# Values and sums of two attention heads spread over four column quarters of TensorE

### What is the reference?

```python
q = q.reshape(b, t, h, dh).transpose(0, 2, 1, 3)          # h = 8, dh = 16, t = 512
...
attn = jnp.einsum('bhqd,bhkd->bhqk', q, k) * scale
attn = jax.nn.softmax(attn, axis=-1)
attn_out = jnp.einsum('bhqk,bhkd->bhqd', attn, v)
attn_out = attn_out.transpose(0, 2, 1, 3).reshape(b, t, d)
outs = []
for e in range(e_cnt):                                     # 4 tiles of 128 rows
    sl = slice(e * n, (e + 1) * n)
    m = d // 2 ** e
    xm = attn_out[:, sl, :m]
    out = jnp.einsum('bnm,om->bno', xm, o_w[:m, :m]) + o_b[:m]
    ...
    outs.append(out + x[:, sl, :])
```

### Which lines change?

For heads 2 and 3, query tile 0 stays in column quarters 2 and 3, and query tile 1 goes to quarters 0 and 1, in `values` and in `sums`: four matmuls of 128 columns where there were two of 256, per step. Their bank regions are then 128 rows by 128 columns instead of 64 by 256, and so are the Ln, the Exp and the quotient of these heads. The projection of tile 1 reads rows 0 to 63 of `attF[1]`, that of tile 0 rows 64 to 127, and the weights of heads 2 and 3 stand in both halves of the rows.

```diff
--- before.py
+++ after.py
@@ -416,17 +416,18 @@
 
 
         HALF_Q = 2 * P
-        value_bank = lambda h: bank[5][:, 0:P * QT[h]] if h < 4 else bank[6][:, 0:P]
-        sum_bank = lambda h: bank[7 if h < 4 else 0][:, 0:P * QT[h]]
+        value_bank = lambda h: bank[5 if h < 4 else 6][:, 0:P]
+        sum_bank = lambda h: bank[7 if h < 4 else 0][:, 0:P]
+        head_tiles = lambda hs: [(h, t, heads[(h + 2 * t) % 4]) for h in hs for t in range(QT[h])]
 
         MOVED = [(slice(0, P), slice(0, P)), (slice(0, 96), slice(P, 2 * P))]
-        upper, whole = slice(64, P), slice(0, P)
+        of_tiles, whole = (slice(64, P), slice(0, 64)), slice(0, P)
 
         LOGS = [[(rows, c, bank[0], rsum[0]) for rows, c in MOVED],
-                [(upper, slice(0, 2 * P), bank[7], rsum[1]), (whole, slice(0, P), bank[0], rsum[2])]]
+                [(whole, slice(0, P), bank[7], rsum[1]), (whole, slice(0, P), bank[0], rsum[2])]]
 
         QUOTIENTS = [[(rows, c, rsum[0], taken, attF[0]) for rows, c in MOVED],
-                     [(upper, slice(0, 2 * P), rsum[1], bank[5], attF[1]), (whole, slice(0, P), rsum[2], bank[6], attF[2])]]
+                     [(whole, slice(0, P), rsum[1], bank[5], attF[1]), (whole, slice(0, P), rsum[2], bank[6], attF[2])]]
         turned_maxima = lambda g: bank[(0, 7)[g]][96:128, 0:64].bitcast(BF16)
         PROB_BANKS = ((1, 2), (3, 4))
 
@@ -857,11 +858,13 @@
                     pe.wait_ge(s("low_keys_summed" if low else "high_keys_summed"), NT - 2)
                     if not low:
                         pe.wait_ge(s("sum_logs"), len(LOGS[0]))
-                    for h in hs:
-                        m = pe.matmul(sum_bank(h)[heads[h % 4]], ones[:], early_sums[:, QCOL[h] - c_0:QCOL[h + 1] - c_0], start=True, stop=False)
+                    for h, t, rows in head_tiles(hs):
+                        c = QCOL[h] + P * t
+                        m = pe.matmul(sum_bank(h)[rows], ones[:], early_sums[:, c - c_0:c - c_0 + P], start=True, stop=False)
                     pe.wait_ge(s("exp_ready"), 2 * (NT + NT - 1) + (1 if low else 2))
-                    for h in hs:
-                        m = pe.matmul(sum_bank(h)[heads[h % 4]], ones[:], pT3[:, NT - 1, QCOL[h]:QCOL[h + 1]], start=False, stop=True)
+                    for h, t, rows in head_tiles(hs):
+                        c = QCOL[h] + P * t
+                        m = pe.matmul(sum_bank(h)[rows], ones[:], pT3[:, NT - 1, c:c + P], start=False, stop=True)
                     m.then_inc(s("sums_made"), 1)
 
                 def values(g, kt):
@@ -878,8 +881,9 @@
                         if kt == 0 and i == 0:
                             pe.wait_ge(s("max_rows_copied"), 2)
                             pe.wait_ge(s("taken"), len(MOVED))
-                        for h in hs:
-                            m = pe.matmul(value_bank(h)[heads[h % 4]], vaug4[:, kt, h, :], pT3[:, kt, QCOL[h]:QCOL[h + 1]], start=kt == 0, stop=kt == NT - 1)
+                        for h, t, rows in head_tiles(hs):
+                            c = QCOL[h] + P * t
+                            m = pe.matmul(value_bank(h)[rows], vaug4[:, kt, h, :], pT3[:, kt, c:c + P], start=kt == 0, stop=kt == NT - 1)
                         if g == 1 and kt == NT - 1 and i == 0:
                             m.then_inc(s("low_values_made"), 1)
                     if kt == NT - 1:
@@ -902,7 +906,7 @@
                 def project_other_heads(t):
                     w = D >> t
                     pe.wait_ge(s("heads_ready"), 2)
-                    m = pe.matmul(projected(t), attF[1][upper, P * t:P * t + P], woG2[upper, 2 * D:2 * D + w], start=False, stop=t == 1)
+                    m = pe.matmul(projected(t), attF[1][of_tiles[t], 0:P], woG2[of_tiles[t], 2 * D:2 * D + w], start=False, stop=t == 1)
                     if t == 0:
                         pe.wait_ge(s("heads_ready"), 3)
                         m = pe.matmul(projected(t), attF[2][:], woG2[:, 3 * D:], start=False, stop=True)
@@ -1616,7 +1620,8 @@
     wo, wo_heads = f["ffn_o_w"].T.reshape(FH, FD, D), np.zeros((P, 4, D), np.float32)
     by_rows = wo_heads.reshape(H, C, 4, D)[:, :FD]
     by_rows[0:4:2, :, 0] = by_rows[1:4:2, :, 1] = wo[0:2]
-    by_rows[2:4, :, 2], by_rows[:, :, 3] = wo[2:4], wo[4:]
+    by_rows[0:2, :, 2] = by_rows[2:4, :, 2] = wo[2:4]
+    by_rows[:, :, 3] = wo[4:]
 
     sums_to_values = (np.arange(P)[:, None] == C * (np.arange(P) // C) + FD + np.arange(P) % FD).astype(np.float32)
     of_head, of_tile = np.zeros((P, FH), np.float32), np.zeros((P, NT), np.float32)
```

### What does the profiler show before the change?

The page is one execution under the profiler, slowest core; times in us unless marked ns, Lnnn a source line. Parts: engine busy times, 40 slices in busy tenths (PEclk is TensorE's granted clock), DMA queues, the critical chain, the costliest instruction groups (busy, mean ns, idle before and its releaser), DMA issues.

```text
span 116.2 us, 4412 instructions; the slowest of 8 cores (114.4 to 116.7 us)
## 1 busy us (share of the span) xinstructions
PE 105.5 (91%) x1844; PEld 65.6 (56%) x1844; DVE 88.9 (77%) x346; ACT 58.8 (51%) x140; POOL 20.0 (17%) x38
## 2 busy tenths in 40 slices
PE   5988989999999999988979998988899897999992
PEld 2456527455454555745646755775586566336771
DVE  1767798999997568679998989888799989322921
ACT  3553217097330316916924973894424342599640
POOL 8107530000344870000000000000009300000000
PEclk9999999999999999999999999999999997699999
DMA  3999989930002100000000112500000000000011
GB/s 97 149 172 268 248 221 411 321 146 6 6 0 62 40 6 0 8 6 3 6 0 0 45 37 60 134 6 3 0 0 6 0 0 0 0 6 0 0 45 45
DMA packets 5492, 7.44 MB, mean 64 GB/s; under 512 B 3473, under 2 KB 4449, under 8 KB 5218
## 3 DMA queue, kind: packets, MB, share of 16 engines
q1 hardware_dynamic: 5328, 7.04, 23.2%
q10 hardware_dynamic: 146, 0.13, 0.4%
HBM read 6.52 MB, written 0.66 MB: 62 GB/s over the span
## 4 chain that ended last, share of the span: by engine, by line
PE 51%; DVE 30%; ACT 8%; issue 6%; POOL 2%; DVEq 0%; ACTq 0%; POOLq 0%
PE psum L503 11%; PE psum L851 4%; PE psum L482 3%; DVE mx_tile L1459 3%; PE psum L882 3%; PE psum L670 2%; PE psum L875 2%; PE psum L747 2%; PE psum L477 2%; PE psum L612 2%; DVE early L1267 2%; PE psum L643 2%; PE psum L661 2%; PE psum L798 2%; DVE prod L327 1%
## 5 line engine op out<-in xcount | busy, mean ns | idle before, releaser
L503 PE MATMUL psum<-onesb 128*128 128x384 bf16 x124 | 26.0, 328 | 0.9 <-ACT early L1073 0.9
L503 PEld LDWEIGHTS psum<-onesb 128*128 128x128 bf16 x124 | 10.6, 97 | 6.3 <-issue 1.0
L1459 DVE TENSOR_REDUCE mx_tile<-psum 128x2 f32<-128x512 f32 (+4 forms) x16 | 10.0, 648 | 0.4 <-PE psum L798 0.3
L1117 ACT ACTIVATE shared<-psum 128x512 f32<-128x512 f32 (+1 forms) x16 | 8.2, 570 | 2.3 <-PE psum L851 2.1
L1187 POOL TENSOR_TENSOR base<-h,fourth 128x512 f32<-128x512 f32 x1 | 1.3, 1267 | 44.2 <-DVE h L1426 44.2
L371 ACT ACT_TABLE_LOAD x6 | 7.7, 1283 | 2.0 <-DVE qk_rest L1196 1.9
L526 PE MATMUL psum<-hT,early 128*128 128x512 f32 (+3 forms) x16 | 7.3, 598 | 0.0
L1005 ACT ACTIVATE WU<-psum 128x128 f32<-128x128 f32 x8 | 2.2, 275 | 10.0 <-PE psum L643 10.0
L747 PE MATMUL psum<-parts,picks 128*96 128x128 bf16 x93 | 6.2, 219 | 0.1
L747 PEld LDWEIGHTS psum<-parts,picks 128*96 128x96 bf16 x93 | 5.8, 123 | 0.5 <-issue 0.3
L798 PE MATMUL psum<-early 96*128 96x128 bf16 (+3 forms) x41 | 5.6, 245 | 0.4 <-DVE mx_tile L1459 0.2
(11 more groups left out here) (273 smaller groups left out, 259.2 us busy)
## 6 DMA issues: line engine op xcount, KB each, us to landing
shared<-in_toep SPq DMA_DIRECT2D x1, 1536.0 KB, 14.7
fourth<-in_fourth SPq DMA_DIRECT2D x1, 1098.0 KB, 18.7
third<-in_third SPq DMA_DIRECT2D x1, 838.0 KB, 16.4
picks<-in_picks SPq DMA_DIRECT2D x1, 576.0 KB, 16.9
early<-in_taps SPq DMA_DIRECT2D x2, 256.0 KB, 7.4
early<-qk_slots SPq DMA_DIRECT2D x2, 192.0 KB, 3.5
picks<-in_picks SPq DMA_DIRECT2D x1, 288.0 KB, 16.9
first<-in_first SPq DMA_DIRECT2D x1, 258.0 KB, 3.4
```

Source lines behind the costliest of these rows:

```text
L503: pe.matmul(bank[to][:, P:], onesb[:, 0:P], onesb[:], start=False, stop=True, skip_group_check=True)
L1117: act.activation(pT3[:, kt, c_0:c_1], bank[b][:, 0:c_1 - c_0], ACT.Exp).then_inc(s("exp_ready"), 1)
L1459: dve.tensor_reduce(mx3[:, t - 1, ns[0]:ns[-1] + 1], bank[MAX_BANKS[i]][:, 0:keys * len(ns)].rearrange("p (m k) -> p m k", k=keys), AX, AL ...
```

### How long did it take before?

| | before |
|---|---|
| time, median of 3 runs | 118.52 us (118.43 to 118.89) |
| the profiled execution: its own time | 119.1 us |
| its span (slowest core, 6) | 116.7 us (the cores 114.4 to 116.7) |
| granted TensorE clock, mean of a core | 0.985 to 1.0 |
| page (span 116.2 us): PE busy | 105.5 us, 91% |
| PEld, DVE, ACT busy | 65.6, 88.9, 58.8 us |

### What was expected?

TensorE was taken to pace the last stretch, with VectorE's running sums as a cap. Terms of 0.42, 0.42 and 0.24 us made 1.08, capped at 0.86 plus 0.21; 0.8 was taken, giving 117.7 us, range 117.3 to 118.3.

### Faster or slower?

Faster: a run takes 1.0% less time than it did.

| | before | after |
|---|---|---|
| time, median | 118.7 us (8 runs of this comparison) | 117.36 us (8 runs) |
| ratio, with its 95% interval | | 0.9899 (0.9864 to 0.9933) |
| spans of the eight cores, profiled run | 114.4 to 116.7 us | 113.4 to 115.3 us |
| the tail: first matmul that moves the sums (L892, after: L896) to the start of the last addition | 8.34 to 8.35 us on all eight cores | 7.21 to 7.22 us on all eight cores |

The kernel got faster by 1.0%, between 0.67% and 1.36%: about 1.2 us of 118.7. The medians contain one or more runs in which a die had a lower clock; the ratios leave those out, and few such runs were left for the experiments, so the experiments are judged by the tail's length, read from each core's chain of waits.

The account below looks back on a forecast made before the run.

Parts of the forecast that it names:

- The step of 0.21 us: Tail on TensorE: each low step of heads 2 and 3, sums or values, should lose 0.21 us.
- The two earliest value steps: First two value steps in the tail: gain only ScalarE's wait of 0.24 us ahead of the last exponentials.
- The cap by VectorE: Ahead of the high sums: VectorE's running sums end at 110.65 us and do not move, so 0.86 us gain at most.
- What stands behind the cap: Behind the high sums' start: a gain of 0.21 us in the last values.
- The sum: Whole tail: terms add to 1.08 us, both bounds allow just over 1 us, and 0.8 us was taken.
- The markdown: From just over 1 us to 0.8 us, since both bounds are met only if every handover is as quick as now.
- The way to the slower side: Sums and last values: 12 added weight-load and matmul pairs, paced by issue, cost 0.05 us each; 119.1 us; chance slower 0.05.

### Why was the prediction right, and which of its terms were mis-sized?

**The main cause.** The kernel is faster by 1.2 us (ratio 0.9899, 0.9864 to 0.9933) because the values and sums of heads 2 and 3 now run in four column quarters of TensorE beside each other, in a tail where TensorE sets the pace. The tail, from the first matmul that moves the first heads' sums to the start of the last addition, took 8.34 us before and 7.21 after, on every core within 0.01 us. A step of values went from 0.77 to 0.57 us. With the same narrow matmuls of heads 2 and 3 left in two quarters that step took 0.79 us and the tail 8.41, so it is the place and not the width that gives the time.

**The step of 0.21 us** was read from the high heads' sums, which already had the new shape: 0.22 us a step where the low ones (heads 2 and 3) took 0.43. Right. The first three value steps gained 0.20 each and the last 0.21; spreading the sums alone, with the values wide, gained 0.42 for two steps. The Trainium skill, "TensorEngine Tiling (Array Packing)", section "Key Properties", says that different tiles can load weights and multiply in parallel; this trace agrees (the 16 pairs of a value step in 0.57 us, against 0.79 with the eight of heads 2 and 3 in two quarters).

**The two earliest value steps** were given 0.24 us together, because ScalarE was taken to be full behind them and its only slack a wait of 0.24. This step missed: they gained 0.40. The slack was no bound. Even ScalarE's last exponentials end 0.40 us sooner in the tail, at 3.73 us (107.29 + 2.06 - 105.62) instead of 4.13 (109.13 + 1.09 - 106.09), for the last four now run in a row in 2.06 us where they stood in two pairs of 1.09 with the wait between them. And TensorE did not wait for them: from the start of the tail to the first sums TensorE took 4.66 us before (106.09 to 110.75) and 4.06 after (105.62 to 109.68), 0.60 less for three value steps, and in both kernels the chain of waits stays on TensorE all through that stretch.

**The cap by VectorE** was forecast as 0.86 us ahead of the high sums, by a running sum that would not move. The running sum did not: from the start of the tail it is ready at 110.65 - 106.09 = 4.56 us before and 110.18 - 105.62 = 4.56 after. In the chain the high sums start at 5.52 before and 4.66 after, 0.86 earlier. The cap was real, but that its size came out to the hundredth is partly luck, because the forecast had one wait in it and there were two. The low sums waited as well, for their own running sum (ready 109.54 - 105.62 = 3.92 us into the tail, their weight loads idle for 0.22), and took 0.60 us instead of the 0.44 of two narrow steps; the 0.86 are 0.60 from the three value steps and 0.26 from the low sums (0.86 to 0.60). Without VectorE's last addition, so with one key tile left out of the sums, the high sums of the new kernel start at 4.49 us (110.94 - 106.45), its tail is 6.89 instead of 7.21 us, and the old one's stays at 8.34: the change put VectorE on the path, at a price of 0.32 us, one half ahead of the high sums and the other in them.

**What stands behind the cap** was forecast as one gain of 0.21 us, that of the last values. The values gave 0.21 there, but the high sums, counted as unchanged, went from 0.44 us (111.61 to 112.05) to 0.60 (110.28 to 110.88): behind its wait for VectorE the first batch of their matmuls takes 0.38 us in the chain instead of 0.22. From the high sums' start to the first projection behind them (L900, L904) it is 1.09 us before and 1.03 after, so 0.06 of the forecast 0.21 were left.

**A term that was missing.** Tile 1 of heads 2 and 3 now lies in rows 0 to 63 and tile 0 in rows 64 to 127, so that their two projections use different row halves of the array and run beside each other: 0.42 instead of 0.64 us. With both read from the same half they took 0.64 again and the tail 7.43. The forecast had the diff's new rows in view and priced them at nothing.

**The sum.** Forecast were 0.86 + 0.21 = 1.07 us, marked down to 0.8 for handovers that might be slower. In the tail they came to 0.86 + 0.06 + 0.22 = 1.14 (1.13 without rounding). The near agreement with 1.07 is partly luck: 0.15 too much behind the cap met 0.22 that nobody had counted. The markdown was not called for, but at 117.7 against a measured 117.36 it cost little.

**The way to the slower side**, pairs paced by issue at 0.05 us each, did not occur: 24 added pairs that stayed in the old quarters cost 0.07 us in all.

What stays open: whether anything ahead of the tail gained too. The time fell by 1.2 us, 0.8 to 1.6 by its interval, and the tail by 1.13, which the interval holds.

### What carries over to other kernels?

When TensorE paces a serial tail and has column quarters with less work than others, spreading the same columns over them was worth here what the busiest quarter lost, and a group of matmuls that already had the shape gave the price (0.21 us a step). But find out which producer the shortened stretch will now reach too early, since two gains that end at one producer do not add (leaving the projections' 0.22 us aside, spread sums alone saved 0.42 us and spread values alone 0.63, together 0.91). Look for such a wait ahead of every batch that needs that producer, and take its price from a run, not from the idle time shown: each cost 0.16 us here. Where operands move to other rows, price the consumers too: two matmuls in different row halves ran in 0.42 us where they had taken 0.64.

### What did the runs show of the hardware beyond what was expected?

- The quarters have orders of their own. With the sums put back to wide matmuls, the program has both heads' matmuls of L865 (each in two passes) ahead of the high sums of L862. The records of core 7, on TensorE's timeline:

```profile
110.45 0.39 PE L865 MATMUL psum<-shared,ones 128*32 128x256 f32 x2
110.60 0.30 PE L862 MATMUL psum<-qk_rest,ones 128*32 128x128 f32 x2
110.67 0.39 PE L865 MATMUL psum<-shared,ones 128*32 128x256 f32 x2
```

  Later work in idle quarters starts ahead of earlier work in busy ones. By these starts the high sums had begun in quarters 0 and 1 before quarters 2 and 3 were free. What counted in this tail was the work of the fullest quarter: the last values took 0.65 us with 256 + 128 columns there and 0.44 with 128 + 128. The Trainium skill, "TensorE: Matmul & The Clock Gate", section "Step-by-step: what each phase is for", says that matmuls stay in program order and only weight loads are pulled ahead; these records show otherwise between quarters, and the measurement decides.
- A wait ahead of a batch of eight pairs cost 0.16 us on the path, twice in the kernel after (0.38 instead of 0.22 us), though the idle time shown ahead of the weight loads is 0.22 and 0.23.
- Two matmuls of 64 rows in different row halves, into different banks, overlap: four records in 0.42 instead of 0.64 us. The Trainium skill, "TensorEngine Tiling (Array Packing)", section "Gotcha 1: PSUM Pressure", states that different row tiles write to different banks; here they are banks 2 and 3, and no run here has them in one.
